# Joint key and query relus and another slot order in a fused linear-attention and mixture-of-experts block

### What is the reference?

```python
xn = _layernorm(x)
# attention
q = elu((xn @ Wq.T + bq).reshape(B, T, H, D)) + 1.0
k = elu((xn @ Wk.T + bk).reshape(B, T, H, D)) + 1.0
v = (xn @ Wv.T + bv).reshape(B, T, H, D)
kv = einsum('bthd,bthe->bhde', k, v)
denom = einsum('bthd,bhd->bth', q, k.sum(axis=1))
attn = (einsum('bthd,bhde->bthe', q, kv) / clip(denom, 1e-06, None)[..., None]) @ Wo.T + bo
# experts, for each token
probs = softmax(xn @ Wg)
topw, topi = top_k(probs, 2);  topw = topw / sum(topw)
h = relu(xn @ W1[e]);  y = h @ W2[e]
out = x + attn + sum over the two experts e of topw * y
```

### What was edited?

ScalarE: the four relus of a tile, each over 256 columns of one PSUM bank, become two over both banks (512 columns), after one semaphore that counts keys and queries together; they, the copy of the logits and the exponential move to the head of the slot, ahead of the attention's copies, the splits and the normalisation, which is dealt out over slots t = 1, 2, 3 one to two slots earlier. TensorE waits for both relus and the copy before it writes the key bank again, and turns the next group's rows at t = 0 and not t = 1. VectorE adds the key and query parts of the slot before, first thing in its slot; its other steps are set anew, and in the tail it scales ahead of the second add. `STEADY` and `LAST` change, and the step SPLIT is named LEAD (ScalarE) and REST (VectorE), which get slots of their own. The statistics of four tiles are taken together at t = 2, and GpSimd's ten operations for the inverse deviation stay there, at t = 3. SyncE, not ScalarE, issues the loads of the experts' raw weights, and the first two expert blocks' loads are issued before the last stores of the attention. The operations of the expert stage are the same.

```diff
--- before.py
+++ after.py
@@ -225,7 +225,6 @@
         stats_ready, m_step, squared, mean_ready, var_ready, rstd_ready, shift_ready = (
             sem(n) for n in ("stats_ready", "m_step", "squared", "mean_ready", "var_ready", "rstd_ready", "shift_ready"))
         xn_ready, xn_turned, xn_hi, xn_split = sem("xn_ready"), sem("xn_turned"), sem("xn_hi"), sem("xn_split")
-        zk_ready, kneg_ready, kpos_ready = sem("zk_ready"), sem("kneg_ready"), sem("kpos_ready")
         z_ready, negative_ready, positive_ready, exp_ready, kq_ready, logits_copied, kx_used = (
             sem(n) for n in ("z_ready", "negative_ready", "positive_ready", "exp_ready", "kq_ready", "logits_copied", "kx_used"))
 
@@ -282,9 +281,9 @@
             s, u = x // NT - 1, x % NT
             return s if 0 <= s < B else None, u
 
-        WEIGH, SCALE, TURN, SPLIT, PROJECT, ADD = range(6)
-        STEADY = (7, 9, 11, 12, 13, 14)
-        LAST = (6, 9, 10, 11, 15, 16)
+        WEIGH, SCALE, TURN, LEAD, REST, PROJECT, ADD = range(7)
+        STEADY = (7, 8, 10, 11, 12, 13, 14)
+        LAST = (6, 9, 10, 11, 13, 15, 18)
 
         def attention(x, what, after=0):
             for g in range(GROUPS):
@@ -352,9 +351,6 @@
 
         def key_row(i):
             return kqf[:, i % KRING]
-
-        def query_row(i):
-            return kqf[:, query_slot(i)]
 
         def key_and_query(i):
             return kqf[:, i % KRING:query_slot(i) + 1:query_slot(i) - i % KRING, :]
@@ -385,6 +381,12 @@
             sp.wait_ge(bo_lo, 1)
             sp.dma_start(bo_both[1:2, :].bitcast(F32), bo_low[1:2, :]).then_inc(bo_moved, 16)
 
+            def load_ffn(c):
+                wait(sp, ffn_split, c - 1)
+                e, kind = chunk(c)
+                src = w1_rows[e][:, kind:kind + 1] if kind < HALVES else w2_rows[e][:, 2 * kind - FC:2 * kind - FC + 2]
+                sp.dma_start(wraw[:, c % 2].rearrange("p (a n) -> p a n", n=src.shape[2]), src).then_inc(ffn_raw[c % 2], 16)
+
             def store_w1(e, h):
                 sp.wait_ge(ffn_split, 4 * e + 2 * h + 1)
                 for u in range(FU):
@@ -402,9 +404,38 @@
                 sp.wait_ge(o_added, j + 1)
                 sp.dma_start(out_rows[g][:, 2 * pair:2 * pair + 2], xr[:, j % XR]).then_inc(out_stored[j % XR], 16)
 
+            def load_w1(b, k, u, e):
...
+            def load_rows(b, k):
...
+            def step(p, ks):
+                for k in ks:
+                    b = STEP * p + k
+                    e = sp.value_load(expert_of[0:1, bass.ds(b, 1)], min_val=0, max_val=E - 1)
+                    load_w1(b, k, 0, e)
+                    load_rows(b, k)
+                    load_w1(b, k, 1, e)
+
+            LAST_LOAD = NT + TILES * (GROUPS - 1) + LAST[ADD] - 2
+
             for at in range(SLOTS):
+                if at == LAST_LOAD + 1:
+                    a_ended(sp)
+                    sp.wait_ge(table_ready, 4)
+                    step(0, range(2))
                 if at % TILES == 0 and at // TILES + 3 < GROUPS:
                     load_x(at // TILES + 3)
+                if at % 2 == 1 and at // 2 + 2 < CHUNKS:
+                    load_ffn(at // 2 + 2)
                 if at < TT and at % 4 == 2:
                     store_w1(at // 8, at % 8 // 4)
                 for pair in range(2):
@@ -418,31 +449,11 @@
                 if g is not None:
                     load_xr(g, 1)
 
-            a_ended(sp)
-            sp.wait_ge(table_ready, 4)
-
-            def load_w1(b, k, u, e):
...
-            def load_rows(b, k):
...
-            def step(p, count, last):
-                for k in range(count):
-                    b = STEP * p + k
-                    e = sp.value_load(expert_of[0:1, bass.ds(b, 1)], min_val=0, max_val=E - 1)
-                    load_w1(b, k, 0, e)
-                    load_rows(b, k)
-                    load_w1(b, k, 1, e)
-
-            blocks(sp, step)
+            step(0, range(2, STEP))
+            step(1, range(STEP))
+            with sp.Fori(2, BLOCKS // STEP) as p:
+                step(p, range(STEP))
+            step(BLOCKS // STEP, range(BLOCKS % STEP))
             for k, s in enumerate(added):
                 sp.wait_ge(s, ADDS * ((BLOCKS - k + 1) // 2))
 
@@ -520,6 +531,7 @@
             count(landed_base[:, :].rearrange("p (j k) -> p j k", k=2), [[ADDS, (BLOCKS - 1) // 2], [0, 2]], route_consts)
             count(token_id[:, :, :].rearrange("p w (g t) -> p w g t", t=TILES),
                   [[2 * GT, UNITS], [GT, 2], [1, TILES]], route_consts, 0, TILES)
+            inverse_deviation(2)
             pool.wait_ge(route_consts, ROUTE_CONSTS)
 
             def name_tokens(w):
@@ -552,8 +564,8 @@
                                             ).then_inc(first_sent if w == 0 and t < TILES else sent[w % 3], 16)
 
             for at in range(SLOTS):
-                if at % TILES == 0 and at // TILES + 2 < GROUPS:
-                    inverse_deviation(at // TILES + 2)
+                if at % TILES == 3 and at // TILES + 3 < GROUPS:
+                    inverse_deviation(at // TILES + 3)
                 w, u = unit(at)
                 if w is not None and u == (0 if w == UNITS - 1 else 1):
                     name_tokens(w)
@@ -590,12 +602,6 @@
         @block.scalar
         def _(act):
 
-            def load_ffn(c):
-                wait(act, ffn_split, c - 1)
-                e, kind = chunk(c)
-                src = w1_rows[e][:, kind:kind + 1] if kind < HALVES else w2_rows[e][:, 2 * kind - FC:2 * kind - FC + 2]
-                act.dma_start(wraw[:, c % 2].rearrange("p (a n) -> p a n", n=src.shape[2]), src).then_inc(ffn_raw[c % 2], 16)
-
             def leading_ffn(c):
                 act.wait_ge(ffn_raw[c % 2], 16 * (c // 2 + 1))
                 e, kind = chunk(c)
@@ -603,7 +609,7 @@
                     wait(act, w1_stored, 16 * FU * (HALVES * e + kind))
                 nc.scalar.copy(chunk_parts(c)[HI], wraw[:, c % 2]).then_inc(ffn_hi, 1)
 
-            def normalize(n, first):
+            def normalize(n, tiles):
 
                 act.wait_ge(shift_ready, n + 1)
                 if n >= XRING:
@@ -613,7 +619,7 @@
                     else:
                         unit_sent(act, w)
                     act.wait_ge(kx_used, TILES * (n - XRING + 1))
-                for t in (first, first + 1):
+                for t in tiles:
                     nc.scalar.activation(xa[:, n % XRING, t, 0:C], xt[:, n % 2, t, :], ACT.Identity,
                                          bias=shift[:, n % 2, t:t + 1], scale=rstd[:, n % 2, t:t + 1]).then_inc(xn_ready, 1)
 
@@ -624,19 +630,14 @@
                     act.wait_ge(xn_turned, HALVES * n + h + 1)
                     nc.scalar.activation(xns[:, n % 2, HI, h], ps_t[:, h, :], ACT.Identity, bias=1.0).then_inc(xn_hi, 1)
 
-            def key_parts(i):
-                act.wait_ge(zk_ready, i + 1)
+            def signed_parts(i):
+                act.wait_ge(z_ready, i + 1)
                 wait(act, kx_used, i - KRING + 1)
-                nc.scalar.activation(key_row(i), ps_k[:, 0:C], ACT.Relu, scale=-1.0).then_inc(kneg_ready, 1)
-                wait(act, kq_ready, i - 1)
-                nc.scalar.activation(positive[:, i % 2, 0], ps_k[:, 0:C], ACT.Relu).then_inc(kpos_ready, 1)
-
-            def query_parts_of(i):
-                act.wait_ge(z_ready, i + 1)
                 if i % TILES == 0:
                     wait(act, q_turned, HALVES * (i // TILES - QRING + 1))
-                nc.scalar.activation(query_row(i), ps_q[:, 0:C], ACT.Relu, scale=-1.0).then_inc(negative_ready, 1)
-                nc.scalar.activation(positive[:, i % 2, 1], ps_q[:, 0:C], ACT.Relu).then_inc(positive_ready, 1)
+                nc.scalar.activation(key_and_query(i), ps_kq[:, :, 0:C], ACT.Relu, scale=-1.0).then_inc(negative_ready, 1)
+                wait(act, kq_ready, i - 1)
+                nc.scalar.activation(positive[:, i % 2], ps_kq[:, :, 0:C], ACT.Relu).then_inc(positive_ready, 1)
 
             def copy_logits(i):
                 w = i // UT
@@ -644,7 +645,6 @@
                 nc.scalar.copy(logits[:, w % 2, i % UT], ps_k[:, C:KG]).then_inc(logits_copied, 1)
 
             def exponential(i):
-                act.wait_ge(kneg_ready, i + 1)
                 act.wait_ge(negative_ready, i + 1)
                 nc.scalar.activation(key_and_query(i), key_and_query(i), ACT.Exp, scale=-1.0).then_inc(exp_ready, 1)
 
@@ -680,47 +680,42 @@
             act.dma_start(staged[:, :, 0:C], rows(wk)).then_inc(proj_raw, 16)
             act.dma_start(staged[:, :, KG:KG + C], rows(wq)).then_inc(proj_raw, 16)
             act.dma_start(xt[:, 1], x_rows[1]).then_inc(x_in[1], 16)
-            load_ffn(0)
-            load_ffn(1)
-            normalize(0, 0)
-            normalize(0, 2)
+            act.dma_start(wraw[:, 0].rearrange("p (a n) -> p a n", a=1), w1_rows[0][:, 0:1]).then_inc(ffn_raw[0], 16)
```

(106 more changed lines are left out.)

### What did one profiled run look like?

One profiled execution on the slowest core, in us unless ns is written; L12 is line 12 of the kernel. 1 busy time (PEld: TensorE's weight loads), 2 busy tenths in 40 slices (PEclk: granted clock), 3 DMA queues, 4 the chain that ended last, 5 costly groups with the idle time before them and its releaser, 6 DMA issues.

```text
span 905.0 us, 19105 instructions
## 1 busy us (share of the span) xinstructions
PE 758.5 (84%) x5548; PEld 718.8 (79%) x5549; DVE 430.7 (48%) x1081; ACT 386.7 (43%) x922; POOL 424.2 (47%) x484
## 2 busy tenths in 40 slices
PE   5676686878786887577599999999999999999992
PEld 4575576767676776456599999999999999999992
DVE  4453557666767667865133333243333334333330
ACT  5666565555554653110043433443443443443441
POOL 5227775726272636600025455454636454544644
PEclk9988889889889988785599999999999999999997
DMA  5325553635364434432579999999999999999973
GB/s 174 99 77 163 167 179 126 195 125 188 116 201 142 160 129 139 149 104 94 188 228 250 261 262 252 247 267 251 267 253 259 248 260 269 239 270 247 267 199 41
DMA packets 86722, 175.33 MB, mean 194 GB/s; under 512 B 10898, under 2 KB 42644, under 8 KB 86676
## 3 DMA queue, kind: packets, MB, share of 16 engines
q1 hardware_dynamic: 52164, 127.64, 43.6%
q0 software_dynamic: 27168, 37.70, 20.5%
q10 hardware_dynamic: 7344, 9.44, 3.8%
HBM read 120.28 MB, written 54.46 MB: 193 GB/s over the span
## 4 chain that ended last, share of the span: by engine, by line
PE 65%; ACT 10%; DVE 9%; issue 6%; DMA 4%; POOL 3%; ACTq 1%; SPq 1%; POOLq 0%; DVEq 0%
PE ps_y L1105 21%; PE ps_h L1105 21%; PE ps_kq L1105 7%; PE ps_o L1105 5%; PE ps_x L1269 4%; PE ps_g L1146 3%; DMA xg<-rows_by_expert 2%; POOL rows_by_expert L550 2%; ACT xa L617 2%; ACT kqf L649 2%; DVE stats L770 1%; PE ps_t L1194 1%; ACT kqf L630 1%; PE ps_o L1211 1%; ACT qs L678 1%
## 5 line engine op out<-in xcount | busy, mean ns | idle before, releaser
L585 POOL DMA_INDIRECT out<-ys,token_u x142 | 220.9, 1555 | 300.1 <-issue 124.0
L1105 PE MATMUL ps_y<-w2s,hts 128*128 x1704 | 220.9, 286 | 0.0
L1105 PE MATMUL ps_h<-xgs,w1b 128*128 128x256 f32 x1704 | 214.5, 282 | 3.0 <-DVE xgs L1076 3.0
L1105 PEld LDWEIGHTS ps_h<-xgs,w1b 128*128 128x128 f32 x1704 | 207.8, 190 | 3.8 <-DVE xgs L1076 3.6
L1105 PEld LDWEIGHTS ps_y<-w2s,hts 128*128 128x128 f32 x1704 | 208.3, 191 | 0.0
L1105 PE MATMUL ps_kq<-wkq,xns 128*128 128x264 f32 (+1 forms) x768 | 127.6, 322 | 69.7 <-ACT logits L644 66.8
L1105 PEld LDWEIGHTS ps_kq<-wkq,xns 128*128 128x128 f32 x768 | 114.1, 215 | 79.5 <-ACT kqf L630 73.5
L550 POOL DMA_INDIRECT rows_by_expert<-xa,slot_u x124 | 128.7, 1038 | 83.1 <-DVE slot_u L858 48.1
L1081 DVE SCALAR_TENSOR_TENSOR hts<-ps_h,hts 128x512 fp32r<-128x512 f32 x142 | 97.4, 686 | 114.3 <-ACT hts L737 114.2
L743 ACT ACTIVATE ys<-ps_y,factor 128x256 f32<-128x256 f32 x142 | 59.6, 471 | 131.6 <-PE ps_y L1105 116.6
L737 ACT ACTIVATE hts<-ps_h 128x512 fp32r<-128x512 f32 x142 | 85.4, 602 | 43.5 <-PE ps_h L1105 43.5
(11 more groups left out here) (158 smaller groups left out, 757.3 us busy)
## 6 DMA issues: line engine op xcount, KB each, us to landing
w1b<-w_split SPq DMA_DIRECT2D x142, 512.0 KB, 5.5
xg<-rows_by_expert SPq DMA_DIRECT2D x71, 266.0 KB, 4.9
wraw<-in_L_ffn_W ACTq DMA_DIRECT2D x32, 256.0 KB, 3.2
w_split<-w1p SPq DMA_DIRECT2D x32, 256.0 KB
xr<-in_L_attn_x SPq DMA_DIRECT2D x32, 256.0 KB, 3.6
out<-xr SPq DMA_DIRECT2D x32, 256.0 KB, 2.1
xt<-in_L_attn_x SPq DMA_DIRECT2D x15, 512.0 KB, 3.9
out<-ys,token_u POOLq DMA_INDIRECT x142, 6.3
```

Of the source, the lines that this page charges most:

```text
L585: pool.indirect_dma_start(out_tokens, bass.IndirectOffsetOnAxis(ap=token_u[:, k, s:s + 1], axis=0), ys[:, k, s], None, compute_op=ALU.add) ...
L1105: ins = nc.tensor.matmul(out, stationary(s_), moving(m_), start=first and i == 0, stop=last and i == len(PASSES) - 1)
```

### What were the times without the change?

| what | value |
|---|---|
| time, median of 3 runs | 915.7 us (913.1 to 916.77) |
| time of the profiled execution | 906.75 us |
| its span | 905.0 us |
| 30 to 355 us: busy PE, DVE, ACT, POOL | 242.74, 202.68, 182.18, 172.39 us; granted clock 0.88 |
| 355 to 432 us: busy PE, DVE, ACT, POOL | 53.55, 52.29, 8.09, 16.40 us; granted clock 0.71 |
| 432 to 905 us: busy PE, DVE, ACT, POOL | 444.75, 162.63, 179.42, 220.85 us; granted clock 0.97 |

### Did it help?

New time over old: 0.9277, so faster.

The changed kernel took 848.6 us (median of four runs, 845.5 to 853.0) against 915.3 us in runs of the kernel before: a ratio of 0.9277, 95% interval 0.922 to 0.9333, so 66.7 us less. Forecast were 883 us, between 861 and 908 us. The profiled execution took 845.6 us, with a span of 843.9 us (before: 905.0 us).

The account below looks back on a forecast made before the run. The prediction held that in-order hand-over between engines, not a full engine, bounds the kernel up to about 360 us. From 915.7 us it took 25 (first stage) and 8 (tail), giving 883 us, between 861 and 908.

Parts of the forecast that it names:

- in-order hand-over costs the time, and no full engine: Token-tile slots up to about 360 us: engines wait on each other's program order; TensorE is busy only 77 of 100 us.
- Some 25 us back in the first stage: Token-tile slots: relus, logits copy and exponential first in ScalarE's slot return some 25 of TensorE's 59.0 us wait.
- TensorE's 59.0 us wait for ScalarE: Time TensorE lost before the key and query products, because ScalarE did normalisations and splits before the relus that free PSUM.
- VectorE's 100.8 us for the exponential: VectorE's wait for ScalarE's exponential, expected mostly to go by adding the parts one slot later; no separate gain given.
- Two wide relus for four, 1.2 and not 1.55 us a slot: ScalarE's slot: two full-width relus, estimated from a 597 ns PSUM read, replace four half-width ones of about 0.39 us.
- slots can hardly go under 4.6 us, by GpSimd: Limit on the gain: 16 GpSimd sends and two runs of deviations need about 27 us, and normalisation needs them sooner.
- About 8 us in the tail: Tail: later adds and earlier scaling remove roughly 2 us of VectorE work in each of about five groups; expert loads go earlier.
- The early expert loads: End of the tail: first expert loads go out earlier, counted within the tail's about 8 us without a size of their own.
- The feared other side, exposed waits for both relus before the next key product: TensorE idle some 0.8 us in 64 slots; half of this beyond the order's gain would make 930 us; slower 0.09.

### Why the prediction had the direction right and half the size

The main cause of the 66.7 us is one step of the change: VectorE adds the key and query parts one slot later, first in its slot. Put alone into the kernel before, it cut the time by 55.6 us (912.4 to 856.8 us, ratio 0.9396), and with it undone in the changed kernel 44 us came back (ratio 0.9762 and not 0.9277; by the two medians, 886.9 and 848.6 us, 38 us). The second cause is the order of the attention's steps in the tail: undone, 16 us came back (865.3 us). Both steps were in the prediction; it put the gain of the first stage down to another cause, and sized the tail at half of what it was worth.

- **That in-order hand-over costs the time, and no full engine: right.** VectorE's work in the first stage hardly changed (busy 203.6 us between 21 and 352 us before, 201.2 us between 21 and 311 us after), while its length fell from 331.3 to 289.6 us. TensorE's busy time fell from 249.3 to 231.0 us for as many products, at a granted clock of 0.92 and not 0.88. Some of the shorter slots may come from that; no run separates it from the shorter waits.

- **Some 25 us back in the first stage: the mis-sized term; it was 41.7 us, and it came from another wait.** The prediction took TensorE's 59.0 us wait for ScalarE as the account, expected some 25 us of it back, and put it down to ScalarE's program: relus first, and two wide ones for four. The other wait, VectorE's 100.8 us for the exponential, it named, expected mostly to go by the later add (it fell to 44.8 us), and gave no price. The runs turn this round. With joint relus at the head of ScalarE's slot, but the add in its own slot, the first stage took 333.2 us, no less than before (331.3 us). With the later add and nothing else it took 277.9 us. Where the add stands in its own slot, all that VectorE has to do after it stands behind that slot's exponential, the split of the turned queries too, which frees the PSUM buffer that TensorE needs before it turns the next rows. In the kernel with the add put back one round reads so: VectorE idle 3.94 us for the exponential, TensorE then 3.75 us for the split, ScalarE then 6.56 us for the key products, and VectorE again 4.34 us for the next exponential. TensorE lost 26.0 us to these splits there, and 6.2 us in the changed kernel. The Trainium skill, page "TensorE: Matmul & The Clock Gate", section "Architectural detail: the array is 16× 32×32, not 1× 128×128", says that ACT and DVE queues are strictly first in, first out; the trace agrees: a split of the weights whose other half was done at 242.35 us began at 251.29 us, 0.61 us after the add ahead of it in VectorE's program, which had kept the engine idle until 250.68 us.

- **The load in ScalarE's program: missed altogether.** The prediction gave the move of the raw weights' loads to SyncE no term. In the kernel before it is worth 35 us by itself (877.2 us). Every second slot there went round a ring: exponential on ScalarE, add and split on VectorE, then ScalarE's load, which waited for that split; ScalarE idled 1.96 us for it at one such place. In the changed kernel the same move is worth nothing (848.6 us with the loads back on ScalarE). The later add parts VectorE's split from the exponential of the same slot, but that isn't all: with the add in its own slot the loads' move brought only 0.6% (894.7 and 886.9 us), within the intervals. Why the ring cost 35 us in the old order and so little in the new one, no run shows. The parts don't add up, in any case: 35 and 55.6 us by themselves, and the whole change, the tail's 16 us included, made 66.7 us. The Trainium skill, page "DMA: Bandwidth & Descriptors", section "Anatomy of one DMA — SWDGE (gpsimd) path", states that a DMA's semaphore wait happens on the issuing sequencer, ahead of dispatch; ScalarE's loads here bear it out, with waits of ScalarE for w1p and w2s of 17.6 and 19.5 us between 50 and 360 us that vanish once SyncE issues them.

- **Two wide relus for four, 1.2 and not 1.55 us a slot: right as a duration, no gain shown.** They took 598 and 595 ns, as forecast. Put back as four, the kernel took 842.9 us (ratio 0.9249, interval 0.9211 to 0.9288), against 848.6 us with two (interval 0.922 to 0.9333), so not slower: ScalarE has idle time ahead of them (77.4 us), so its busy time isn't what a slot costs.

- **That slots can hardly go under 4.6 us, by GpSimd: the number was met by luck, the reason is wrong as a floor.** The prediction's terms (16 sends of 1.04 + 0.3 us, two deviations of 3.6 us) give 28.6 us and not its 27 us, and that for eight slots, 3.6 us each; what makes 4.6 us of it isn't said. (Its 5.1 us for a slot before is 5.26 us by the adds.) Slots took 4.60 us, but with the same sends and all ten deviation operations on GpSimd the kernel with the later add alone ran them in 4.41 us. There the normalisation that needs the sends stands one to two slots later. With eight of the ten operations taken off GpSimd, the changed kernel's slots took 4.52 us and the time was 838.8 us, a difference that the intervals don't settle.

- **About 8 us in the tail: mis-sized; it was 21.6 us in the profiled executions, and 16 us in the timed runs with the old order put back.** The prediction took 2 us of VectorE work out of five rounds. The period between two reciprocals fell by 2.71 us (9.44 to 6.73) in the round that it went by, and over the last four rounds from 40.08 to 28.17 us. What left the chain of waits was TensorE's turn and output products, 6.64 us of that old round and nothing of the new one: with the adds two slots later and the scaling ahead of the second of them, VectorE's own list fills the round. The prediction also left out the clock. TensorE's granted clock in the tail, a mean of its two levels of 1.2 and 2.4 GHz, was 0.69 before, where it waited 20.0 us for scaled queries, and 0.86 after, where it waited 10.4 us; 271 products were busy for 46.66 us, where 274 had taken 59.15 us. In the old order, where the products stand in the chain, the length goes with the clock: the tail took 96.0 us and 97.7 us at 0.64 (in the changed kernel with the old order put back, and in the kernel before with the later add), 94.8 us at 0.69 and 89.6 us at 0.76. In the new order it hardly does: 73.2 us at 0.86, and 73.5 to 74.4 us at 0.80 to 0.83 in five other kernels. The early expert loads, which the sum counted in, gave nothing to be seen: with them kept and the tail's order put back, the stretch from last add to first expert product was 96.0 us, against 94.8 us before.

- **The feared other side, exposed waits for both relus before the next key product: it did not come.** TensorE's wait for the logits copy fell from 59.0 to 13.5 us; with four relus and their own semaphores put back it was 9.9 us, so the joint wait costs 4 us at most, and none that the times show.

Left open: why the first stage is 11.7 us longer in the changed kernel (289.6 us) than with the later add alone (277.9 us). Joint relus (287.6 us with four) and the deviations on GpSimd (284.5 us with fewer) are each at most a part; the other moves of the new order were not tried one by one. Nor was the add's delay parted from its move to the head of VectorE's slot, or the later add tried with the new tail alone; by the stages above that pair would be about 12 us ahead of the changed kernel (an estimate: 277.9 + 73.2 us against 289.6 + 73.2 us).

### What carries over to other kernels?

When an engine with an in-order program idles long before one instruction that needs another engine's result of the same step, price all that stands behind it, however unfull the engine is: giving that instruction a step of delay, one call moved, was worth 55.6 us here. A DMA issue that waits for another engine's work is better placed in the program of an engine that has nothing else to do: that was worth 35 us in one order here and nothing in another. Parts of a new order needn't add up, so each is to be tried alone and undone alone before one is called the cause. And of a chain of waits, first ask which engines' work stands in it: the gain of the tail came less from shorter work than from TensorE's products leaving the chain.

### What did the runs show of the hardware that was not expected?

A relu over both PSUM banks (512 columns) took 598 ns, and one over a single bank (256 columns) 398 ns: twice the columns cost 1.5 times as long. And operations off TensorE became a little longer in the new order, in equal windows from 50 to 300 us: the mean of a GpSimd send went from 1035 to 1097 ns and of a ScalarE normalisation from 594 to 622 ns. It isn't how closely the slots are packed: with the add put back, at slots as long as before, they took 1106 and 624 ns, and in the old order with the later add, at the shortest slots of all, 1076 and 600 ns. No run here tells why.
